# Attention maxima from relu of score differences and a fused add-and-maximum, with the attention moved into the near branch

## The edit

A score of the lower half of a quarter's keys is paired with one of the upper half, and max(a, b) is computed as relu(a - b) + b. VectorE subtracts the upper keys from the lower ones once. For each of the 16 looks TensorE makes 1024 score differences (two matmuls) and 1024 scores of the upper keys (two matmuls), ScalarE takes the relu of the differences into SBUF, and VectorE adds the scores to it and takes the maximum in one instruction. TensorE makes the differences of a look together with the scores of the look before. The attention becomes a function that VectorE and TensorE call inside the branch for the near case, ahead of the gathering code, and again behind that code for the far case. The statistics of the first half of the output are taken earlier, ScalarE's exponential table is loaded before the keys are taken, and some waits at the start of the softmax are redrawn.

```diff
+        key_diffs = arena[:, 0:BLK]
...
+        DIFF_BANKS, LOOK_BANKS = (slice(0, 2), slice(2, 4)), (slice(4, 6), slice(6, 8))
         KEY_BANKS, QUERY_BANKS, VALUE_BANKS, SUM_BANKS, PICK_BANKS = (0, 2), (1, 3), (4, 5), (6, 7), (6, 7)
-        TOTAL_BANKS = (6, 0)
+        TOTAL_BANKS, MAXIMA_BANKS = (6, 0), (0, 7)
...
+                v.wait_ge(dense_read, NBLK - 1)
+                quarter_stats(0, x_own[:, 0:BLK])
                 finish_dense(NBLK - 1)
...
-            def far_tiles():
+            def attention_or_far_tiles():
                 far = v.value_load(beyond[0:1, 0:1], min_val=0, max_val=1)
+                steps_so_far, packed_so_far = count[0], packed_count[0]
+                with v.If(far == 0):
+                    v.wait_ge(dense_read, NBLK)
+                    quarter_stats(1, x_own[:, BLK:2 * BLK])
+                    attention()
+                count[0], packed_count[0] = steps_so_far, packed_so_far
...
+                    for h in range(QBLK):
+                        quarter_stats(h, x_own[:, BLK * h:BLK * h + BLK])
+                    attention()
...
+            def key_differences():
+
+                v.wait_ge(keys_ready, QBLK)
+                v.tensor_tensor(key_diffs, keys[:, 0:BLK], keys[:, BLK:2 * BLK], ALU.subtract).then_inc(diffs_ready, 1)
...
-            def largest(look):
-
-                j, t, e = look // (2 * SUBQ), look // 2 % SUBQ, look % 2
-                v.wait_ge(looked, look + 1)
-                v.reduce_max(maxes[:, j, t, e:e + 1], psum[:, 4 * e:4 * e + 4, :].rearrange("p a n -> p (a n)"), AXIS_X).then_inc(maxed, 1)
+            def largest(k):
+
+                t, e = divmod(k, 2)
+                v.wait_ge(over, k + 1)
+                v.wait_ge(looked, k + 1)
+                v.tensor_tensor_reduce(out=probs[:, k % 4, :], in0=psum[:, LOOK_BANKS[k % 2], :].rearrange("p a n -> p (a n)"),
+                                       in1=probs[:, k % 4, :], scale=1.0, scalar=LOWEST, op0=ALU.add, op1=ALU.max,
+                                       accum_out=maxes[:, t // SUBQ, t % SUBQ, e:e + 1]).then_inc(maxed, 1)
...
+            def attention():
+                normalise_packed(NORM_3)
+                l3_normed()
+                take_queries(0)
+                key_differences()
+                take_queries(1)
+                take_residual()
+                for k in range(PAIRS):
+                    largest(k)
+                    if k == 2 * SUBQ - 1:
+                        negated(0)
+                negated(1)
+                for p in range(2 * ROUNDS * QBLOCKS):
+                    sum_probs(p)
+                    if p == 2 * ROUNDS + 3:
+                        invert_totals(0)
+                    if p == 2 * ROUNDS + 5:
+                        divide_sums(0)
+                invert_totals(1)
+                divide_sums(1)
...
+            def differences_above_zero(k):
+
+                act.wait_ge(differed, k + 1)
+                wait(act, maxed, k - 3)
+                act.activation(probs[:, k % 4, :], psum[:, DIFF_BANKS[k % 2], :].rearrange("p a n -> p (a n)"), ACT.Relu)\
+                    .then_inc(over, 1)
...
+                if p < 4:
+                    act.wait_ge(maxed, PAIRS - 3 + p)
...
+            act.preload_act_table(ACT.Exp)
             for h in range(QBLK):
                 take_keys(h)
-            act.preload_act_table(ACT.Exp)
+            differences_above_zero(0)
             for k in range(2):
                 read_values(k)
+            for k in range(1, PAIRS):
+                differences_above_zero(k)
             maxima_rows(0)
...
-            def far_tiles():
+            def attention_or_far_tiles():
                 far = pe.value_load(beyond[0:1, 0:1], min_val=0, max_val=1)
+                with pe.If(far == 0):
+                    attention()
                 with pe.If(far == 1):
...
-            def look_for_maxima(look):
-
-                j, t, e = look // (2 * SUBQ), look // 2 % SUBQ, look % 2
-                at = BLK * j + P * t
-                if look == 0:
+            def look_for_maxima(n):
+
+                e = n % 2
+                if n == 0:
+                    pe.wait_ge(diffs_ready, 1)
+                    pe.wait_ge(queries_ready, 1)
+                if n == 1:
                     pe.wait_ge(keys_ready, QBLK)
                     pe.wait_ge(queries_ready, QBLOCKS)
-                if look == 1:
                     pe.wait_ge(values_read, 2)
+                if n == 2:
                     pe.wait_ge(residual_ready, QBLOCKS)
-                if look == 2 * SUBQ + 2:
-                    pe.wait_ge(nm_rows, 1)
-                wait(pe, maxed, look - 1)
-                for r in range(QUARTERS):
-                    last = pe.matmul(psum[:, 4 * e + r, :], queries[QUARTER[r], at:at + P], keys[QUARTER[r], BLK * e:BLK * (e + 1)],
-                                     start=True, stop=True)
-                last.then_inc(looked, 1)
+
+                if n < PAIRS:
+                    wait(pe, over, n - 1)
+                if n:
+                    wait(pe, maxed, n - 2)
+                for i in range(2):
+                    if n < PAIRS:
+                        r = 2 * e + i
+                        differences = pe.matmul(psum[:, DIFF_BANKS[e].start + i, :], queries[QUARTER[r], P * (n // 2):P * (n // 2 + 1)],
+                                                key_diffs[QUARTER[r], :], start=True, stop=True)
+                    if n:
+                        r = 2 * (1 - e) + i
+                        scores = pe.matmul(psum[:, LOOK_BANKS[1 - e].start + i, :], queries[QUARTER[r], P * ((n - 1) // 2):P * ((n - 1) // 2 + 1)],
+                                           keys[QUARTER[r], BLK:2 * BLK], start=True, stop=True)
+                if n < PAIRS:
+                    differences.then_inc(differed, 1)
+                if n:
+                    scores.then_inc(looked, 1)
...
-                pe.wait_ge(maxed, 2 * LOOKS if j else 2 * SUBQ + 1)
+                if j:
+                    pe.wait_ge(maxed, PAIRS)
+                else:
+                    pe.wait_ge(over, PAIRS - 1)
...
+                if g == 0:
+                    pe.wait_ge(over, PAIRS)
+                if g == 1:
+                    pe.wait_ge(maxed, PAIRS - 1)
...
+                if g == 0:
+                    pe.wait_ge(maxed, PAIRS)
...
+                for n in range(PAIRS + 1):
+                    look_for_maxima(n)
+                turn_maxima(0)
+                for g in range(ROUNDS * QBLOCKS):
+                    score(g)
+                    if g:
+                        weigh(g - 1)
+                    if g == 0:
```

More of the change, by code:

```diff
@@ L73 @@
 RING = 3
+LOWEST = -3.0e38
+PAIRS = 2 * LOOKS
 NM_STEPS = 5
@@ L301, in build @@
         values_filled = sem("values_filled"); values_read = sem("values_read")
-        looked = sem("scores_for_maxima"); maxed = sem("maxed"); nm_steps = sem("nm_steps")
+        looked = sem("scores_for_maxima"); differed = sem("score_differences"); over = sem("differences_above_zero")
+        diffs_ready = sem("key_differences_ready"); maxed = sem("maxed"); nm_steps = sem("nm_steps")
         nm_ready = sem("nm_ready"); nm_mm = sem("nm_mm"); nm_rows = sem("nm_rows")
@@ L1141, in l3_normed, with take_queries, take_residual @@
                 step(v.tensor_tensor(value_bias[:, 1:2], value_bias[:, 0:1], norm[own, NORM_3, 1:2], ALU.add))
[L1143 to L1149, removed]
+            def take_queries(j):
+                here = slice(BLK * j, BLK * j + BLK)
+                v.wait_ge(filled, 2 * (j + 1))
+                v.tensor_scalar(queries[:, here], psum[:, QUERY_BANKS[j], :], score_bias[:, 0:1], None, ALU.add)\
+                    .then_inc(queries_ready, 1)
+            def key_differences():
+                v.wait_ge(keys_ready, QBLK)
+                v.tensor_tensor(key_diffs, keys[:, 0:BLK], keys[:, BLK:2 * BLK], ALU.subtract).then_inc(diffs_ready, 1)
+            def take_residual():
                 v.wait_ge(picked, QBLOCKS)
@@ L1249, in _ @@
             dense()
[L1250 to L1267, removed]
+            attention_or_far_tiles()
         @block.scalar
@@ L1496, in read_values @@
                     .then_inc(values_read, 1)
+            def differences_above_zero(k):
[3 more added lines that the diff above has]
+                    .then_inc(over, 1)
             def maxima_rows(j):
                 act.wait_ge(nm_mm, j + 1)
-                act.activation(max_rows[:, BLK * j:BLK * j + BLK], psum[:, 7 if j else 0, :], ACT.Identity).then_inc(nm_rows, 1)
+                act.activation(max_rows[:, BLK * j:BLK * j + BLK], psum[:, MAXIMA_BANKS[j], :], ACT.Identity).then_inc(nm_rows, 1)
             def exponentials(p):
@@ L1908, in turn_maxima @@
+                if n < PAIRS:
+                    differences.then_inc(differed, 1)
+                if n:
+                    scores.then_inc(looked, 1)
             def turn_maxima(j):
```

(25 more changed lines are left out.)

## The computation

```python
f1 = jnp.einsum('oc,bcn->bon', w1, xf) + b1[None, :, None]
f2 = jnp.einsum('oc,bcn->bon', w2, xf) + b2[None, :, None]
f3 = jnp.einsum('oc,bcn->bon', w3, xf) + b3[None, :, None]
A = jax.nn.softmax(jnp.einsum('bcn,bcm->bnm', f1, f2), axis=-1)
out = jnp.einsum('bcm,bnm->bcn', f3, A) + xf
```

## The kernel as it stood

| what | before |
|---|---|
| median of 3 runs | 570.6 us (568.63 to 573.68) |
| profiled execution: its time, and the span of its slowest core | 569.17 us, 567.4 us |
| TensorE busy in the span | 471.1 us (83%) |
| VectorE busy | 460.4 us (81%) |
| ScalarE busy | 346.5 us (61%) |
| end of the last band convolution's addition | 459.28 us |
| first and last maximum of a look start | 473.72 us, 509.78 us |
| first turned score starts | 512.12 us |
| granted TensorE clock, mean of this core | 0.915 |

### Profiler output for the unedited kernel

How to read it: one execution, slowest core, us unless ns; L and a number is a source line. 1 busy time by engine, 2 the same in 40 slices (tenths; PEclk the granted TensorE clock), 3 DMA queues, 4 the chain that set the end, 5 groups by cost and what they waited for, 6 DMA issues and landing times. The chain is left out here.

```text
span 567.4 us, 9992 instructions; the slowest of 8 cores (556.6 to 567.4 us)
## 1 busy us (share of the span) xinstructions
PE 471.1 (83%) x3914; PEld 287.0 (51%) x3914; DVE 460.4 (81%) x582; ACT 346.5 (61%) x471; POOL 50.0 (9%) x116
## 2 busy tenths in 40 slices
PE   0892689999999999176688899999999958578984
PEld 0342568888888888124154555555555513122320
DVE  5925389999999999878676988888887848997996
ACT  3753567766677665357487688887888612006762
POOL 7968100000000000200000000000000000000000
PEclk9998789999999999657879899999999978768997
DMA  4214853785667760001400000000000000000000
GB/s 83 59 42 81 116 142 95 105 147 95 119 123 111 140 94 1 2 0 28 114 12 19 1 1 2 2 1 1 1 3 2 1 5 1 0 1 0 1 6 5
DMA packets 26811, 25.03 MB, mean 44 GB/s; under 512 B 5220, under 2 KB 25476, under 8 KB 26628
## 3 DMA queue, kind: packets, MB, share of 16 engines
q1 hardware_dynamic: 26756, 24.31, 22.6%
HBM read 20.74 MB, written 1.18 MB: 39 GB/s over the span
## 5 line engine op out<-in xcount | busy, mean ns | idle before, releaser
L745 DVE TENSOR_TENSOR and_products_or_weighted<-psum,tile_data 128x768 f32<-128x768 f32 x96 | 86.6, 949 | 18.7 <-PE psum L1624 15.9
L1797 PE MATMUL psum<-hat_x_odd_or_band_images,e_rows_or_l_or_quad_rows 64*128 64x192 f32 x768 | 91.0, 358 | 2.7 <-DVE tile_data L1063 1.9
L1624 PE MATMUL psum<-e_rows_or_l_or_quad_rows 128*128 128x256 f32 x288 | 68.4, 394 | 17.1 <-ACT e_rows_or_l_or_quad_rows L1303 15.2
L1797 PEld LDWEIGHTS psum<-hat_x_odd_or_band_images,e_rows_or_l_or_quad_rows 64*128 64x128 f32 x768 | 62.9, 192 | 29.5 <-issue 24.5
L1063 DVE TENSOR_TENSOR tile_data<-psum,quads 128x768 f32<-128x768 f32 x64 | 60.9, 954 | 19.4 <-PE psum L1797 19.4
L1624 PE MATMUL psum<-e_rows_or_l_or_quad_rows,hat_x_odd_or_band_images 128*128 128x256 f32 x288 | 69.1, 386 | 0.0
L1624 PEld LDWEIGHTS psum<-e_rows_or_l_or_quad_rows 128*128 128x128 f32 x288 | 55.8, 198 | 25.2 <-issue 15.4
L1434 ACT ACTIVATE quads<-psum,minus_band_rows 128x768 f32<-128x768 f32 x64 | 54.2, 898 | 20.2 <-PE psum L1759 20.1
L1624 PEld LDWEIGHTS psum<-e_rows_or_l_or_quad_rows,hat_x_odd_or_band_images 128*128 128x128 f32 x288 | 52.3, 190 | 9.4 <-issue 3.0
L1812 PE MATMUL psum<-tile_data,conv_rep 128*32 128x256 f32 x576 | 46.0, 394 | 4.5 <-DVE tile_data L1063 2.9
L1509 ACT ACTIVATE quads<-psum 128x1024 f32<-128x1024 f32 x32 | 31.3, 1023 | 27.7 <-PE psum L1928 27.6
(11 more groups left out here) (229 smaller groups left out, 698.3 us busy)
## 6 DMA issues: line engine op xcount, KB each, us to landing
products_or_attention<-positions SPq DMA_DIRECT2D x30, 576.0 KB, 9.3
products_or_attention<-positions SPq DMA_DIRECT2D x4, 288.0 KB, 16.8
x_of_both_or_own_quarter<-in_x SPq DMA_DIRECT2D x4, 256.0 KB, 4.4
positions<-scratch SPq DMA_DIRECT2D x4, 256.0 KB, 2.8
products_or_attention<-products_or_attention SPq DMA_DIRECT2D x21, 32.0 KB, 1.9
e_rows_or_l_or_quad_rows<-e_rows_or_l_or_quad_rows SPq DMA_DIRECT2D x4, 132.0 KB
x_own_packed<-in_x_packed SPq DMA_DIRECT2D x1, 512.0 KB, 4.4
e_rows_or_l_or_quad_rows<-e_rows_or_l_or_quad_rows SPq DMA_DIRECT2D x4, 104.0 KB
```

Source lines behind the costliest of these rows:

```text
L745: v.tensor_tensor(out4, mixed, weights_of_pairs[:, n, 3 * ky:3 * ky + 3, :, :].rearrange("p k j b -> p k (j b)") [:, :, :, None].to_broadc ...
L1624: last = pe.matmul(MIX[ky][:, PAIR_TAP * kx:PAIR_TAP * (kx + 1)], hat_x[n % 2][:, 3 * ky + kx, :], img_t[:, 2 * n + ky:2 * n + ky + ROWS4, ...
L1797: last = pe.matmul(psum[:, 2 * m + side, UNIT // 4 * u:UNIT // 4 * (u + 1)], windows[mine, u, C * row:C * (row + 4)], hats[mine, u, :, :], ...
```

## Expected

VectorE was taken to bound the kernel where the change acts, with sixteen maxima of 2284 ns. The gains 15 - 3 + 1.5 + 2 = 15.5 us, rounded down to 15, gave 556 us, between 549 and 566.

## Measured

Run time went down by 3.0%.

The changed kernel takes 555.58 us (median of 4 runs, 553.38 to 556.74), against 572.14 us for the kernel before (4 runs, 568.63 to 573.83): ratio 0.9698, with an interval of 0.9653 to 0.9743. The profiled execution took 553.38 us, with a span of 551.5 us on its slowest core, core 0.

The account below looks back on a forecast made before the run.

Parts of the forecast that it names:

- 1.4 us a look and 15 us gained: In the 16 looks for the maxima: 22 us in place of 37.8 us, about 15 us gained, all on the chain.
- three engines near 1.2 us and a handover: In each look: VectorE, ScalarE and TensorE near 1.2 us each, with a handover between them, giving 1.4 us.
- To cost the fused instruction like the addition of the same size: In VectorE's part of each look: the fused add-and-maximum over 1024 elements costs like the 1222 ns addition.
- The strongest way to miss: In the looks: TensorE stays at 2.13 us or the fused instruction costs 2284 ns, and the branch gives nothing: 574 us.
- The longer pipeline: Ahead of the first maximum: filling difference, relu, score and maximum, with value copies between the relus, costs about 3 us.
- The branch: Ahead of the first matmul behind the branch: attention inside it removes most of the 3.55 us without issue, counted as 2 us.
- The start of the softmax: Behind the looks: the first scores of the softmax no longer wait for the last maximum, 1.5 us back.

## Afterwards

### Why the prediction was right, and where its terms were off

Forecast were 556 us, between 549 and 566; measured 555.58. The direction, the cause and most of the size were right; two terms and one omission nearly cancel, which is luck.

The main cause: VectorE's maximum over 2048 scores, 2284 ns, became a fused add-and-maximum over 1024, 1223 ns and 83 ns for the read-out, while TensorE and ScalarE do the other half beside it. The forecast was 1.4 us a look and 15 us gained. Measured were 1.36 us and 15.7 us (38.34 to 22.64 from the first maximum to the end of the last). With the new maxima alone, and the attention behind the branch as before, the kernel took 555.68 us (ratio 0.9727) and the attention was 14.8 us shorter, of the 16.3 us of the whole change. With the fused instruction halved, the looks went from 22.64 to 19.45 us, so it stands on the path that sets the pace.

The forecast had the pace of a look as three engines near 1.2 us and a handover; it did not name the ring that gives 1.36 us. In the trace a maximum (1.25 us with its read-out) frees two banks, TensorE fills them with scores (1.20 us), and with two handovers of 0.13 us this makes 2.71 us for two looks. VectorE waits for the scores, in the later looks 0.34 us in every second one, and starts two maxima 1.15 us apart where it need not wait. With its instruction halved the ring of relu and differences took over at 1.13 us a look.

To cost the fused instruction like the addition of the same size (1222 ns) was right: it took 1223 ns. The Trainium skill, "VectorE: DVE Perf Modes", section "The TRN2 errata — SBUF-src ops pay a fixed extra latency per instruction", gives (N + 151) / 0.96 GHz for an f32 addition of two tensors; for N = 1024 that is an estimate of 1224 ns. The trace's 1223 ns agrees, though the instruction here also takes a maximum and one of its operands lies in PSUM.

The strongest way to miss was TensorE at 2.13 us a look, a time that it took in the kernel before at a granted clock of 0.50. It came on three cores only and for a short time: in the looks of five of the eight cores the granted clock was 0.97 to 0.99, where the two halves of the looks before had 0.67 and 0.81; on the other three it stood at 0.50 for the first 4 us, and the looks took 23.2 us in place of 22.5.

The longer pipeline was put at 3 us with the copies of the values between the relus; it cost 3.7 us (7.30 to 11.00 from the keys to the first maximum). The mechanism was right, the size too low. Of the 3.7 us, 3.45 were there with the new maxima alone (10.75 us), where the first scores ran at the full clock: relu 1.02 us, copies 0.99, TensorE's second step 1.20, and the handovers. With the attention inside the branch two more things meet. TensorE's clock was granted at 0.50 when it made the first scores, behind a pause of 2.2 us, and on core 0 they took 2.15 us; and the keys ran at the full clock, which with the branch alone brought 0.7 us. With the copies ahead of the first relu the stretch took 7.61 us, and 3.4 of the 3.7 us were back.

The branch was put at 2 us, because a 3.59 us matmul behind it was thought to hide part of the normalisation; this is the step that failed most. Measured were 3.3 us (7.12 to 3.81 from the last addition to the keys). The matmul itself starts earlier and runs in 1.88 us (granted clock 1.00, where it had 0.50), off the chain, and the first half of the statistics, 0.68 us, is done while VectorE would wait. The wait had stood in the profile with nothing to release it, 2.56 us ahead of VectorE's statistics and 3.55 us from the addition to TensorE's matmul; with the attention behind the branch again it was back (3.46 us). The Trainium skill, "Runtime: NRT & Kernel Launch", section "Instruction fetch mechanics", says that a taken branch to a page that is not loaded waits for a DMA of that page. The trace is in line with it: the instruction queues carried 4 packets in the 3.5 us of the wait, and 2 in the stretch from the addition to the keys of the changed kernel. That one of them ended the wait is not shown.

Left out of the sum was the end: from VectorE's last instruction to the end of the span the changed kernel takes 3.13 us, the one before 2.07. It follows the place of the attention: 3.02 us with the branch moved alone, 2.06 us with the maxima changed alone. The store of the result then waits 2.7 us in place of 1.3, with three packets of the instruction queues beside it. On all 16 cores of the two kernels with the attention behind the branch it waits 1.3 us and no such packet is near. Their presence alone does not do it: on two cores of the kernel with the halved instruction the packets are there and the store waits 1.3 and 1.4 us. That these packets are what delays it was not tried. So on top of the new maxima the branch was worth 1.5 us of the attention (93.53 to 92.02 us), not 3.3: the end took back 1.1, the lower clock in the first scores and looks most of the rest.

The start of the softmax was put at 1.5 us and gave 1.7.

By the stretches: -15.7 + 3.7 - 1.7 - 3.3 - 0.55 + 1.1 = -16.45 us (the medians of the whole differ by 16.3), against the -15.5 that was rounded to -15.

### What to carry to other kernels

Where one engine reads PSUM for a whole stage and the others idle, an algebraic split (here max(a, b) = relu(a - b) + b) that hands half of the elements to them can shorten the stage, here from 38.3 to 22.6 us. Work out beforehand every ring in which one engine frees what another fills: here maximum and scores at 1.36 us a look, relu and differences at 1.13, VectorE alone at 1.15. A longer pipeline pays its filling once, and what stands between its first steps on an in-order engine counts in full: look there for work that can go ahead of the first step. For a gain of a few microseconds compare stretches that start at a common event on each core, since whole times here vary more than that.

### What the runs showed of the hardware

In the changed kernel TensorE paused for 2.2 us behind the first differences, and on seven of the eight cores its granted clock fell from 1.00 to 0.50, the lower of its two levels, before the pause ended, on the eighth 0.3 us after its end: for the very step that the new pipeline waits for. With the attention behind the branch the same step, behind a pause of the same length, ran at the full clock on all eight cores; what makes the difference is not shown. With the halved instruction the looks took 18.4 us on the cores granted 0.98 of the clock in them, and 19.4 to 19.5 us on those granted 0.90, where it stood at 0.50 at first. Two fused instructions of 1.22 us that followed without a wait started 1.15 us apart. Behind the branch over the skipped code VectorE stood for 2.6 us, and TensorE's first matmul came 3.6 us behind the addition; with the attention inside the branch these waits were gone, and the end of the program was 1.0 us longer.
